# Later stages and evenly spread ends for the last visits, and two row pairs without a middle visit

### Which function is being tuned?

```python
def reference(x, adj, h, W, b):
    # first layer
    x = layernorm(x + 0.9 * (adj @ x) + 0.1 * h)
    # second layer
    fc = x @ W + b
    d = sum(adj, axis=1)
    s = 1.0 / (sqrt(d) + 1e-8)
    x = layernorm(x + (adj * s[:, None] * s[None, :]) @ fc)
    return x            # x: 8192 x 128, adj: 8192 x 8192, all float32
```

### What does the change do?

`MIDDLE` loses its second entry, so that row pairs 2 and 3 have no MID visit; the chunks that it did (36 batches) are done in their LAST visits. The LAST visits come in a new order: the first five do all but their newest chunk first, and the newest chunks of all 16 visits are then placed at even distances among the rest of the work. The stages of a LAST visit's end are moved back, and `last_moments` waits for its own forerunner.

```diff
 LAST_SUM = 2
 LAST_ROWS = 2
 LAST_STATS = 4
-LAST_DEVIATION = 5
-LAST_SCALES = 6
-LAST_NORMALISE = 6
-LAST_STORE = 7
+LAST_DEVIATION = 6
+LAST_SCALES = 7
+LAST_NORMALISE = 9
+LAST_STORE = 10
...
-MIDDLE = {6: (0, 1), 7: (2, 3)}
+MIDDLE = {6: (0, 1)}
...
+HELD = ((4, 0), (5, 0), (6, 0), (0, 0), (1, 0))
+REST = ((2, 0), (2, 1), (7, 0), (3, 0), (3, 1), (7, 1), (4, 1), (5, 1), (6, 1), (0, 1), (1, 1))
...
-    def last(r, half):
+    others, ready, taken = [], [], 0
+    for r, half in HELD + REST:
         done = [i for i, rows in MIDDLE.items() if r in rows]
         visits.append((LAST, r, half))
-        return [(len(visits) - 1, c, False) for c in range(done[0] if done else r, chunks)]
-
-
-    held = [last(r, half) for r in (chunks - 4, chunks - 3) for half in range(2)]
-    for visit in held:
-        steps += visit[:-1]
-    for visit, (r, half) in zip(held, ((chunks - 2, 0), (chunks - 2, 1), (0, 0), (0, 1))):
-        steps += visit[-1:] + last(r, half)
-    for r, half in ((2, 0), (2, 1), (1, 0), (3, 0), (3, 1), (chunks - 1, 0), (chunks - 1, 1), (1, 1)):
-        steps += last(r, half)
+        mine = [(len(visits) - 1, c, False) for c in range(done[0] if done else r, chunks)]
+        others += mine[:-1]
+        ready.append((len(others), mine[-1]))
+    ahead = ready[len(HELD) - 1][0]
+    steps += others[:ahead]
+    for k, (needs, newest) in enumerate(ready):
+        upto = max(needs, ahead + (len(others) - ahead) * k // (len(ready) - 1), ahead + taken)
+        steps += others[ahead + taken:upto]
+        taken = upto - ahead
+        steps.append(newest)
     return visits, steps
...
             def last_moments(f):
                 dve.wait_ge(last_turned, f + 1)
+                if f > 0:
+                    dve.wait_ge(last_stats_ready, f)
                 moments(last_nat[f % 2], last_meanvar(f), last_bn_ready, last_stats_ready, f)
```

### Where does the old version spend its time?

The page is one execution under the profiler, slowest core; times in us unless marked ns, Lnnn a source line. Parts: engine busy times, 40 slices in busy tenths (PEclk is TensorE's granted clock), DMA queues, the critical chain, the costliest instruction groups (busy, mean ns, idle before and its releaser), DMA issues.

```text
span 1526.0 us, 16316 instructions
## 1 busy us (share of the span) xinstructions
PE 1460.0 (96%) x6464; PEld 1201.4 (79%) x6464; DVE 1065.8 (70%) x1009; ACT 899.6 (59%) x947; POOL 44.3 (3%) x88
## 2 busy tenths in 40 slices
PE   5989999999999999999999999999999999997875
PEld 4768888888888888888888888888888888886664
DVE  5889977767676666555676766657666756987775
ACT  6787856656555555444565565545555545765655
POOL 0000000000000000000000000000000000000000
PEclk9999999999999999999999999999999999998988
DMA  9999988887887877666798888978887888997871
GB/s 372 351 336 371 373 304 309 320 289 280 296 282 251 283 243 251 228 242 234 238 337 278 325 295 283 332 256 294 304 285 257 303 273 307 389 386 298 313 273 42
DMA packets 65515, 445.80 MB, mean 292 GB/s; under 512 B 7840, under 2 KB 8096, under 8 KB 14240
## 3 DMA queue, kind: packets, MB, share of 16 engines
q1 hardware_dynamic: 59040, 423.78, 77.2%
q0 software_dynamic: 6400, 20.98, 3.6%
HBM read 434.24 MB, written 10.49 MB: 291 GB/s over the span
## 4 chain that ended last, share of the span: by engine, by line
PE 86%; ACT 5%; DVE 5%; issue 2%; DMA 1%; ACTq 0%; SPq 0%; POOLq 0%; POOL 0%; DVEq 0%
PE acc L764 56%; PE acc L773 28%; ACT high L540 3%; DVE low L383 3%; DMA x_raw<-in_x_dram 1%; PE nat L808 1%; ACT normed L608 1%; DVE bn L408 1%; ACT x_raw L527 1%; PE nat L782 0%; PE side L800 0%; DVE acc_sb L465 0%; ACT std L600 0%; DVE x_sum L370 0%; DVE acc L412 0%
## 5 line engine op out<-in xcount | busy, mean ns | idle before, releaser
L383 DVE TENSOR_TENSOR low<-adj_in,high 128x2048 fp32r<-128x2048 f32 x400 | 910.5, 2288 | 363.4 <-ACT high L540 359.8
L540 ACT CAST high<-adj_in 128x2048 fp32r<-128x2048 f32 x400 | 759.6, 1917 | 364.4 <-PE acc L764 279.4
L764 PE MATMUL acc<-high,x_split 128*128 128x512 f32 x2304 | 645.0, 399 | 47.3 <-ACT high L540 47.3
L764 PEld LDWEIGHTS acc<-high,x_split 128*128 128x128 f32 x2304 | 438.1, 192 | 143.8 <-issue 36.4
L764 PE MATMUL acc<-high,y_split 128*128 128x512 f32 x1792 | 501.4, 392 | 1.2 <-ACT high L540 1.2
L764 PEld LDWEIGHTS acc<-high,y_split 128*128 128x128 f32 x1792 | 336.5, 189 | 71.8 <-issue 2.0
L773 PE MATMUL acc<-low,x_split 128*128 128x512 f32 x1152 | 367.5, 394 | 0.0
L773 PE MATMUL acc<-low,y_split 128*128 128x512 f32 x896 | 294.8, 390 | 0.0
L773 PEld LDWEIGHTS acc<-low,x_split 128*128 128x128 f32 x1152 | 220.0, 191 | 47.0
L773 PEld LDWEIGHTS acc<-low,y_split 128*128 128x128 f32 x896 | 168.7, 188 | 35.4
L547 ACT ACTIVATE acc_sb<-acc,by_row 128x512 f32<-128x512 f32 x16 | 11.0, 688 | 56.2 <-PE acc L773 56.2
(11 more groups left out here) (58 smaller groups left out, 311.0 us busy)
## 6 DMA issues: line engine op xcount, KB each, us to landing
adj_in<-in_adj_dram SPq DMA_DIRECT2D x400, 1024.0 KB, 5.5
part_scratch<-normed POOLq DMA_DIRECT2D x19, 256.0 KB, 5.2
x_raw<-in_x_dram SPq DMA_DIRECT2D x8, 512.0 KB, 7.0
h_in<-in_L_gnn_h_dram POOLq DMA_DIRECT2D x16, 256.0 KB, 5.0
part_in<-part_scratch POOLq DMA_DIRECT2D x16, 256.0 KB, 6.2
out_dram<-normed POOLq DMA_DIRECT2D x16, 256.0 KB, 4.8
normed<-part_scratch POOLq DMA_DIRECT2D x8, 256.0 KB, 4.7
part_scratch<-h_in POOLq DMA_DIRECT2D x5, 256.0 KB, 6.6
```

The source lines that it names most:

```text
L383: nc.vector.tensor_tensor(low[:, t, :, :], adj_in[:, t, :, :], high[n % HIGHS][:, :, :].bitcast(F32), ALU.subtract).then_inc(low_ready, 1)
L540: nc.scalar.copy(high[n % HIGHS][:, :, :], adj_in[:, t, :, :]).then_inc(high_ready, 1)
L764: last = nc.tensor.matmul(to, split[:, k * BATCH + s, u, :], high[n % HIGHS][:, s, :], start=begins_here and s == 0 and u == 1, stop=False)
```

### How long did it take before?

| what | value |
|---|---|
| median time | 1529.09 us |
| time of the profiled execution | 1528.09 us |
| span of the profiled execution | 1526.0 us |
| TensorE (PE) busy | 1460.0 us, 96% |
| VectorE (DVE) busy | 1065.8 us, 70% |
| ScalarE (ACT) busy | 899.6 us, 59% |
| DMA | 445.80 MB, mean 292 GB/s |
| mean granted clock of TensorE | 0.982 |

### Faster or slower?

The edit saved 3.1% of the run time.

The kernel after takes 1482.22 us (median of 4 runs, 1478.83 to 1483.84), the kernel before 1529.07 us in the same comparison: a ratio of 0.9691 with a 95% interval of 0.9673 to 0.971, so 46.9 us faster.

The account below looks back on a forecast made before the run. TensorE was taken to bound while no visit ends, a wait between engines once visits end in succession. Start 1186, TensorE 282 and tail 12 gave 1480 us; 2 us outside the span and a few for stalls, less double-counted turning, gave 1483 (1473 to 1502).

Parts of the forecast that it names:

- a pure move: 36 batches of 2.72 us go from under sixth- and seventh-chunk work into the last stretch, which then begins at 1186 us.
- the whole loss: At visit ends, ScalarE's 53.4 us wait for the shift and VectorE's following 46.5 us wait, claimed to go.
- the lower clock: TensorE's granted clock from 1360 us on in the kernel before: 0.83 to 0.98, then 0.76.
- the rival: At visit ends: in-order engines keep each end's 3.6 us cost, 16 ends giving 1538 us; chance of slower 0.03.
- The sum for the last stretch: Behind the first visits: 100 batches of 2.72 us plus 16 x 0.6 us of turning, 282 us of TensorE, then tail.
- tail: The time behind the last batch, claimed to stay 11 or 12 us.
- its bound: VectorE in the last stretch: 229 us against TensorE's 238 for the 84 batches among which visits end.
- The DMA's rate: In the last stretch: about 105 MB beyond the ring's eight batches at 389 GB/s, 269 us.

### Why was the prediction right, and where its steps were off?

The forecast was 1483 us (1473 to 1502), and the measured time is 1482.22 us. That the two lie within 1 us is luck in part: four runs of the kernel after spread over 5 us.

**The main cause is that ScalarE no longer waits at a visit's end for a value that VectorE works out in the same batch step.** Every engine goes through the batches of the matrix in one order; for each, ScalarE casts a high part, VectorE subtracts it, and TensorE multiplies both. The work that finishes a visit, such as the normalisation on ScalarE, is placed a number of batches behind its end. When the normalisation stood in the step of the scales, ScalarE waited there until VectorE had subtracted the batch just cast (2.29 us) and computed the shift, and cast nothing meanwhile; TensorE then ran dry. In the new kernel with only the normalisation put back into the step of the scales, the time is 1504.54 us: some 22 us of the gain are gone from this one placement. With all the old stages it is 1512.82 us, 30.6 us more than after; with the deviation one step behind the statistics, as it was, and the later stages otherwise at their new distances from it, the time is 1479.85 us, so that placement costs nothing by itself. ScalarE's wait for the shift fell from 53.4 us to 5.8 us, and TensorE's waits for a high part from 22.1 us to none. The Trainium skill, "PSUM — Partial Sum Buffer", section "Engine vs sequencer instructions", states that the queues of ScalarE and VectorE are strictly first in, first out. The trace agrees: in the kernel with the old stages ScalarE stood 2.64 us at one normalisation, and the next cast began only behind it.

**The removal of the middle visits brought the rest, and the prediction had put it down as a pure move.** The prediction took 36 batches of 2.72 us out of the early part, added the same 98 us to the last stretch, and credited the whole loss to the place of the normalisation. That step failed. The later stages alone give 1502.82 us, the removed middle visits alone 1512.13 us, and both together, in the old order, 1481.28 us: about 28 us, 19 us and 50 us against the kernel before (1531.01 us beside them). The middle visits had left row pairs 2 and 3 with last visits of 2 batches each, so that a visit could end only 4 batches behind the visit before the last. TensorE turns the sums of a visit into rows, and this waits for the normalisation of the visit before the last, since only two PSUM buffers are there to turn into: 9.2 us in 5 waits before, 14.2 us in 4 waits with the later stages alone, 1.5 us when the middle visits are gone too. So the later stages alone take away the waits for a high part and make the waits of turning longer, and the two gains nearly add (28 + 19 against 50).

**A good third of the gain is clock.** From the end of the first visits on, TensorE's idle time fell by 31 us, and some 18 us more came from matmuls that had run at a lower granted clock (0.92 on average over that stretch before, 0.99 after). The prediction named the lower clock but gave it no term; it lies inside the loss that the prediction took away whole.

**The new order of the ends does nothing.** The forecast gave it no term of its own, and the old order with the two other parts takes 1481.28 us. What makes the ends far enough apart is the length of the visits of row pairs 2 and 3, 10 or 12 batches, in either order.

**The cost of an end in the rival was too high.** The rival priced each end at 3.6 us, all of the loss before divided by the ends, and came to 1538 us if that cost were kept. This counts TensorE's turning, 0.6 us an end, twice, in the 3.6 us and in the 1480 us that it was added to; without that the rival gives 1528 us. With the old stages in the new plan the time is 1512.82 us: of the 3.0 us an end beyond the turning, 1.9 came back. The rest belonged to the close ends: their removal alone gave 19 us, 1.2 us an end.

**The sum for the last stretch held.** It gave 282 us of TensorE's work and 12 of tail. TensorE is busy 240.00 of the 240 us from 1200 to 1440 us at a granted clock of 1.00, and from the last copy of a first visit's sums, about 2.5 us into the stretch, to the end of the span 289.1 us pass where the sum gave 291.5. The stretch began 3.7 us later than the sum had it, so that the two small errors nearly cancel. VectorE was forecast busy 229 of 238 us and was busy 222.58 of 240; its bound was near, and is not reached.

**The DMA's rate was set too low.** The forecast took 389 GB/s, the mean of four windows of the kernel before in which the DMA engines were shown as busy all the time, as what they can bring. With the DMA share again at 1.01 they brought 403 GB/s on average from 1200 to 1440 us, and 418 in one window of 20 us. The term was not the largest one, so the time didn't suffer. The Trainium skill, "DMA: Bandwidth & Descriptors", section "Where 436 GB/s comes from", puts the ceiling of the 16 ports at 435 GB/s; the highest 20 us window of all these kernels, 423 GB/s with the old order of the ends, lies 3% under it.

### What carries over to other kernels?

When in-order engines share one software pipeline, don't put a consumer on another engine into the same step as its producer if that step holds a long instruction ahead of the producer that itself waits for the consumer's engine. Here moving the normalisation from none to two steps behind was worth over 20 us (one step was not tried), and moving the deviation from one to two steps was worth nothing. Later stages lengthen the life of each buffer, so look next at the reuse distance: with two buffers to turn into and the normalisation 7 steps behind the turning, a visit that ended 4 batches behind the visit before the last cost up to 6.1 us of waiting, and one 6 batches behind at most 0.7 us. When a change has several parts, price them apart and don't divide the whole loss by the number of events: here two different waits stood behind one average.

### What did the runs show of the hardware that was not expected?

- A DMA share of 1.00 is not a fixed rate: shares of 0.99 and 1.00 stood beside 370 to 397 GB/s in 20 us windows before, and shares of 1.00 and 1.01 beside 382 to 418 GB/s after, with 1 MB transfers in both.
- A short gap can cost TensorE more than half as much again in clock, or nothing. In the new kernel with the old stages, a gap of 2.66 us was followed by 8 matmuls of 3.51 us in all instead of 1.98, at a granted clock of 0.50; behind another gap of 2.66 us the 8 took 2.08 us. Of its 13 gaps ahead of a high part, 4 were followed by slow matmuls (those of 2.17, 2.66, 2.93 and 3.04 us), while others of 2.18, 2.31, 2.33 and 2.66 us were not.
- In the kernel before with the later stages alone, VectorE was busy 19.79 of 20 us from 1360 us on, beside ScalarE at 16.67, and TensorE still had no gap. The subtraction took 2286 ns on average from 1186 us on, as at the lower load of the kernel before (2288 ns).
